# The n gate's sums in two alternating banks, merged chain-count copies, and a GRU step without 1 - z

**Trace summary.** The page is one execution under the profiler, slowest core; times in us unless marked ns, Lnnn a source line. Parts: engine busy times, 40 slices in busy tenths (PEclk is TensorE's granted clock), DMA queues, the critical chain, the costliest instruction groups (busy, mean ns, idle before and its releaser), DMA issues. The chain is left out here.

```text
span 298.9 us, 8081 instructions; the slowest of 8 cores (283.2 to 298.9 us)
## 1 busy us (share of the span) xinstructions
PE 275.0 (92%) x2095; PEld 255.9 (86%) x2095; DVE 217.4 (73%) x1055; ACT 210.6 (70%) x798; POOL 92.0 (31%) x211
## 2 busy tenths in 40 slices
PE   5799999999999999999999968998999989969774
PEld 4599998999898999999999957898999988968653
DVE  2489999999898998898999853455555557661852
ACT  1579897998899999999988753654646544527631
POOL 4245434447464644353443210000000003022630
PEclk9689999999999999999999995999999999979968
DMA  5987001211100000000000000000000000000002
GB/s 131 220 220 180 3 1 37 50 27 43 27 4 0 3 4 0 4 0 4 0 3 1 2 1 1 2 0 6 19 2 22 0 14 10 0 3 3 0 18 60
DMA packets 18911, 8.45 MB, mean 28 GB/s; under 512 B 4373, under 2 KB 18856, under 8 KB 18856
## 3 DMA queue, kind: packets, MB, share of 16 engines
q1 hardware_dynamic: 17892, 7.35, 10.2%
q10 hardware_dynamic: 964, 0.46, 0.6%
HBM read 6.37 MB, written 1.05 MB: 25 GB/s over the span
## 5 line engine op out<-in xcount | busy, mean ns | idle before, releaser
L1114 PE MATMUL bank<-xa_s,w_t 128*128 128x128 f32 x384 | 68.9, 287 | 0.7 <-DVE pre_s L855 0.3
L1114 PEld LDWEIGHTS bank<-xa_s,w_t 128*128 128x128 f32 x384 | 57.7, 200 | 2.3 <-DVE pre_s L855 0.8
L491 POOL TENSOR_TENSOR zw_s<-z_s,w_s 128x128 f32<-128x128 f32 x64 | 29.2, 456 | 67.4 <-ACT z_s L588 67.2
L1114 PE MATMUL bank<-w_s,w_t 128*128 128x128 f32 x258 | 43.9, 293 | 0.0
L1114 PEld LDWEIGHTS bank<-w_s,w_t 128*128 128x128 f32 x258 | 33.8, 191 | 1.5 <-DVE w_s L869 0.2
L602 ACT ACTIVATE h_a<-x_res,rs_a 128x128 f32<-128x128 f32 x64 | 30.8, 482 | 5.2 <-DVE rs_a L822 5.2
L700 ACT ACTIVATE r<-bank 128x128 f32<-128x128 f32 x40 | 11.1, 278 | 31.2 <-PE bank L1114 31.2
L849 DVE SCALAR_TENSOR_TENSOR hn_s<-bank,bcol,r_s 128x128 f32<-128x128 f32 x64 | 22.3, 349 | 11.1 <-ACT r_s L579 6.5
L1114 PE MATMUL bank<-m_s,w_t 128*128 128x128 f32 x126 | 27.3, 299 | 0.1
L457 POOL TENSOR_TENSOR rs_a<-rs_a,mhalf 128x2 f32<-128x2 f32 x32 | 25.6, 799 | 2.5
L1157 PE MATMUL bank<-pick,h_a 128*128 128x128 f32 x128 | 25.2, 280 | 0.0
(11 more groups left out here) (193 smaller groups left out, 760.7 us busy)
## 6 DMA issues: line engine op xcount, KB each, us to landing
x_res<-in_x_dram SPq DMA_DIRECT2D x15, 256.0 KB, 6.8
adj_s<-in_adj_dram SPq DMA_DIRECT2D x4, 128.0 KB, 7.2
adjn_scr<-low_s SPq DMA_DIRECT2D x1, 512.0 KB, 4.1
out_dram<-o_s SPq DMA_DIRECT2D x4, 128.0 KB, 2.1
h_own<-h_rows SPq DMA_DIRECT2D x24, 16.0 KB, 1.8
x_res<-in_x_dram SPq DMA_DIRECT2D x2, 128.0 KB, 3.5
w<-in_L_gnn_W_dram SPq DMA_DIRECT2D x2, 128.0 KB, 2.2
w_nat<-in_L_gnn_W_ih_dram ACTq DMA_DIRECT2D x1, 192.0 KB, 4.9
```

The lines of the kernel that those rows point to most:

```text
L491: g_.tensor_tensor(zw_s[:, :], z_s[:, :], w_s[:, t % 2, :], ALU.mult).then_inc(zo_done, 1)
L1114: return mm(out_, l, r, start=start, stop=True, skip_group_check=True)
```

**Old kernel.**

| what | value |
|---|---|
| time, median of 3 | 300.64 us (299.71 to 300.79) |
| time of the profiled execution | 300.87 us |
| span of its slowest core (core 3) | 298.9 us |
| spans of the 8 cores | 283.2 to 298.9 us |
| rounds in 90 to 150 us | 24 (2.5 us each) |
| busy in 120 to 150 us | PE 29.92, VectorE 27.09, ScalarE 29.19 us of 30 |
| busy in 150 to 180 us | PE 27.31, VectorE 24.05, ScalarE 22.14 us of 30 |
| granted TensorE clock, 30 to 180 us | 1.00 |

**Reference program.**

```python
h = relu(layernorm(x))
score = h @ pool_p / norm(pool_p)
vals, idx = top_k(score, k)                    # k = 128: all nodes, ordered by score
xin = h[idx] * tanh(vals)[:, None]
r = sigmoid(xin @ Wi_r.T + b + W @ Wh_r.T + b)
z = sigmoid(xin @ Wi_z.T + b + W @ Wh_z.T + b)
n = tanh(xin @ Wi_n.T + b + r * (W @ Wh_n.T + b))
W = (1.0 - z) * n + z * W                      # the next graph starts from this W
out = A @ (h @ W)
```

**Modification.** The n sums of even and odd steps go to two banks. The input product of n then waits only for the n gate of two steps ago, and in TensorE's order it moves from behind the gather and the chain counts to directly behind the r input product, ahead of `spread`. The second n bank was that of layer 0's output, which moves into the free quarter of the bank of the turned weights. ScalarE no longer computes `1 - z`: VectorE forms `m = (z - 1) * n`, the new state is `z * w - m`, and a negated copy of `W_hr` serves the product with m. The two lanes of a chain count are copied in one 256-column instruction (with one sum for both) in place of two. In VectorE's order `mean_rstd_a` and `mean_rstd_b` move behind `gate_n2`.

```diff
-                need(act, omz_done, t)
+                need(act, m_done, t)
                 a.activation(z_s[:, :], bZ[:, 0:P], ACT.Sigmoid, bias=z_bias[:, t:t + 1]).then_inc(z_done, 1)
-                act.wait_ge(z_done, t + 1)
-                need(act, m_done, t)
-                a.activation(omz_s[:, :], z_s[:, :], ACT.Copy, scale=-1.0, bias=1.0).then_inc(omz_done, 1)
...
-                    else:
-                        a.activation(power[:, lane, hop % 2, :], src, ACT.Copy, accum_out=found[:, lane, hop - FIRST_SWEEPS + 1, m:m + 1]).then_inc(s_pow[lane], 1)
+                else:
+                    a.activation(flat(power[:, hop % 2, :, :]), src, ACT.Copy,
+                                 accum_out=found[:, hop - FIRST_SWEEPS + 1, m:m + 1]).then_inc(s_pow, 1)
...
-                v.tensor_tensor(m_s[:, :], omz_s[:, :], n_s[:, :], ALU.mult).then_inc(m_done, 1)
+                v.scalar_tensor_tensor(out=m_s[:, :], in0=z_s[:, :], scalar=1.0, in1=n_s[:, :], op0=ALU.subtract,
+                                       op1=ALU.mult).then_inc(m_done, 1)
...
-                v.tensor_tensor(w_s[:, (t + 1) % 2, :], m_s[:, :], zw_s[:, :], ALU.add).then_inc(w_ready, 1)
+                v.tensor_tensor(w_s[:, (t + 1) % 2, :], zw_s[:, :], m_s[:, :], ALU.subtract).then_inc(w_ready, 1)
...
-            pipeline(ROUNDS, [(GRU, chain(gate_n)), (2, chain(second(mean_rstd_a))), (GRU + 6, own(mean_rstd_b)), (GRU, chain(gate_n2)), (6, chain(rank)), (0, chain(stats_a)),
+            pipeline(ROUNDS, [(GRU, chain(gate_n)), (GRU, chain(gate_n2)), (2, chain(second(mean_rstd_a))), (GRU + 6, own(mean_rstd_b)), (6, chain(rank)), (0, chain(stats_a)),
...
             def gru_in_n(t):
+                need(pe, pre_done, t - 1)
                 if t == 0:
                     pe.wait_ge(s_setp, 3)
-                need(pe, pre_done, t)
-                add(bN[:, 0:P], w_t[:, W_IH + 2, :], xa_s[:, t % XN, 0, :], True).then_inc(n_gi, 1)
+                add(bN[t % 2][:, 0:P], w_t[:, W_IH + 2, :], xa_s[:, t % XN, 0, :], True)
...
-                    add(bR[:, 0:P], w_t[:, W_HH, :], m_s[:, :]).then_inc(r_ps, 1)
+                    if t == 1:
+                        pe.wait_ge(s_neg, 1)
+                    add(bR[:, 0:P], whr_neg[:, :], m_s[:, :]).then_inc(r_ps, 1)
...
-            pipeline(ROUNDS, [(GRU, chain(gru_state)), (GRU, chain(gru_state_w)), (GRU - 1, chain(gru_in_r)), (6, chain(spread)),
-                             (7, chain(pick_rows)), (1, prep_chains), (GRU - 1, chain(gru_in_z)), (GRU - 1, chain(gru_in_n)),
+            pipeline(ROUNDS, [(GRU, chain(gru_state)), (GRU, chain(gru_state_w)), (GRU - 1, chain(gru_in_r)), (GRU - 1, chain(gru_in_n)), (6, chain(spread)),
+                             (7, chain(pick_rows)), (1, prep_chains), (GRU - 1, chain(gru_in_z)),
```

More of the change, by code:

```diff
@@ L82, in graph_layers @@
         w_t = sb("w_t", [P, 13, P])
+        whr_neg = sb("whr_neg", [P, P])
         w1 = sb("w1", [P, 2, P])
@@ L120, in graph_layers @@
         power = sb("power", [P, 2, 2, P], BF16)
-        found = sb("found", [P, LANES, len(MORE_SWEEPS), NBK])
+        found = sb("found", [P, len(MORE_SWEEPS), NBK])
         more_f = sb("more_f", [1, len(MORE_SWEEPS), NBK])
@@ L139, in graph_layers @@
         hn_s, pre_s, zw_s = sb("hn_s", [P, P]), sb("pre_s", [P, P]), sb("zw_s", [P, P])
-        omz_s, m_s = sb("omz_s", [P, P]), sb("m_s", [P, P])
+        m_s = sb("m_s", [P, P])
         wn_s = sb("wn_s", [P, 2, P])
@@ L177, in graph_layers @@
         s_flag = sem("flags_ready")
-        s_pow_ps, s_pow = [sem(f"power_product{i}") for i in range(2)], [sem(f"power_copied{i}") for i in range(2)]
+        s_pow_ps, s_pow = sem("power_products"), sem("powers_copied")
         s_cnt_ps, s_more, s_last = sem("chains_counted"), sem("more_ready"), sem("last_rows_ready")
@@ L189, in graph_layers @@
         r_done, z_done, n_done = sem("r_ready"), sem("z_ready"), sem("n_ready")
-        n_gi = sem("n_gate_input_sum")
+        xa_used = sem("gate_inputs_of_xa")
         hn_done, pre_done, zo_done = sem("hn_scaled"), sem("n_input_ready"), sem("zw_ready")
-        m_done, w_ready, omz_done = sem("omz_n_ready"), sem("w_ready"), sem("omz_ready")
+        m_done, w_ready, s_neg = sem("n_part_ready"), sem("w_ready"), sem("negated_weights")
         wt_ps, wn_sb = sem("w_new_turned"), sem("w_new_copied")
@@ L228, in graph_layers @@
         q_cb, q_o, o_st = sem("conv_biased"), sem("out_ready"), sem("out_stored")
-        bR, bZ, bN, bPrep, bSB, bXA, bW, bO = banks
+        bR, bZ, bN0, bPrep, bSB, bXA, bW, bN1 = banks
+        bN = (bN0, bN1)
         NB, NW3 = 9, 7
@@ L257, in graph_layers, with chain_hop @@
         CLEAR = 4
-        def chain_hop(t, lane):
+        def chain_hop(t):
             m, hop = divmod(t - CHAIN_AT, HOPS)
@@ L562, in copy_weights1 @@
                 act.wait_ge(s_wt_ps, 3)
-                a.activation(bcol[:, 0:6], bO[:, 0:6], ACT.Copy).then_inc(s_wt_sb, 1)
+                a.activation(bcol[:, 0:6], bN1[:, 0:6], ACT.Copy).then_inc(s_wt_sb, 1)
                 act.wait_ge(s_wt_sb, 2)
                 a.activation(w_s[:, 0, :], w_t[:, W_0, :], ACT.Copy).then_inc(w_ready, 1)
+                a.activation(whr_neg[:, :], w_t[:, W_HH, :], ACT.Copy, scale=-1.0).then_inc(s_neg, 1)
             def copy_weights2(t):
@@ L614, in copy_xa @@
                 act.wait_ge(xa_ps, t + 1)
-                need(act, n_gi, t - XN + 1)
+                need(act, xa_used, t - XN + 1)
                 need(act, out_ps, own_last(t - XN + 1))
@@ L632, in chain_copies @@
             def chain_copies(t):
[L634 to L644, removed]
-                    else:
-                        a.activation(power[:, lane, hop % 2, :], src, ACT.Copy, accum_out=found[:, lane, hop - FIRST_SWEEPS + 1, m:m + 1]).then_inc(s_pow[lane], 1)
+                m, hop = chain_hop(t)
+                if m is None:
+                    return
+                act.wait_ge(s_pow_ps, HOPS * m + hop + 1)
+                src = bPrep[:, 0:LANES * P]
+                if hop == 0:
+                    a.activation(flat(flag_t), src, ACT.Copy).then_inc(s_pow, 1)
+                elif hop < FIRST_SWEEPS - 1:
+                    a.activation(flat(power[:, hop % 2, :, :]), src, ACT.Copy).then_inc(s_pow, 1)
+                else:
+                    a.activation(flat(power[:, hop % 2, :, :]), src, ACT.Copy,
+                                 accum_out=found[:, hop - FIRST_SWEEPS + 1, m:m + 1]).then_inc(s_pow, 1)
             def copy_wn(t, g):
@@ L789, in biases @@
                     dve.wait_ge(s_setp, 2)
-                    v.tensor_scalar(z_bias[:, :], bN[:, P:P + T], bias[:, 1:2], None, ALU.add).then_inc(s_setp, 1)
+                    v.tensor_scalar(z_bias[:, :], bN0[:, P:P + T], bias[:, 1:2], None, ALU.add).then_inc(s_setp, 1)
             def biases1(t):
@@ L801, in r_biases @@
                     dve.wait_ge(s_spread, 3)
-                    v.tensor_copy(br_bc[:, :], bN[:, 0:P]).then_inc(s_rb, 1)
+                    v.tensor_copy(br_bc[:, :], bN0[:, 0:P]).then_inc(s_rb, 1)
             dve.wait_ge(s_const, 10)
@@ L848, in gate_n @@
                 dve.wait_ge(r_done, t + 1)
-                v.scalar_tensor_tensor(out=hn_s[:, :], in0=bN[:, P:2 * P], scalar=bcol[:, 5:6], in1=r_s[:, :],
+                v.scalar_tensor_tensor(out=hn_s[:, :], in0=bN[t % 2][:, P:2 * P], scalar=bcol[:, 5:6], in1=r_s[:, :],
                                        op0=ALU.add, op1=ALU.mult).then_inc(hn_done, 1)
@@ L854, in gate_n2 @@
                 need(dve, n_done, t)
-                v.scalar_tensor_tensor(out=pre_s[:, :], in0=bN[:, 0:P], scalar=bcol[:, 2:3], in1=hn_s[:, :],
+                v.scalar_tensor_tensor(out=pre_s[:, :], in0=bN[t % 2][:, 0:P], scalar=bcol[:, 2:3], in1=hn_s[:, :],
                                        op0=ALU.add, op1=ALU.add).then_inc(pre_done, 1)
@@ L859, in new_m @@
                 dve.wait_ge(n_done, t + 1)
-                dve.wait_ge(omz_done, t + 1)
+                dve.wait_ge(z_done, t + 1)
                 need(dve, r_ps, t + 1)
-                v.tensor_tensor(m_s[:, :], omz_s[:, :], n_s[:, :], ALU.mult).then_inc(m_done, 1)
+                v.scalar_tensor_tensor(out=m_s[:, :], in0=z_s[:, :], scalar=1.0, in1=n_s[:, :], op0=ALU.subtract,
+                                       op1=ALU.mult).then_inc(m_done, 1)
             def new_w(t):
@@ L868, in new_w @@
                 need(dve, z_ps, t)
-                v.tensor_tensor(w_s[:, (t + 1) % 2, :], m_s[:, :], zw_s[:, :], ALU.add).then_inc(w_ready, 1)
+                v.tensor_tensor(w_s[:, (t + 1) % 2, :], zw_s[:, :], m_s[:, :], ALU.subtract).then_inc(w_ready, 1)
             def x1(t, g):
                 dve.wait_ge(out_ps, g + 1)
-                v.tensor_tensor(x_of(g), x_of(g), bO[:, 0:P], ALU.add).then_inc(x1_done, 1)
+                v.tensor_tensor(x_of(g), x_of(g), bW[:, 3 * P:4 * P], ALU.add).then_inc(x1_done, 1)
             def stats_b(t, g):
@@ L928, in link_flags @@
```

(47 more changed lines are left out.)

**After the run.** Change in run time: +3.0%.

The changed kernel takes 309.68 us (median) against 300.17 us before: the ratio is 1.0302, with a 95% interval of 1.0254 to 1.0351. It is slower, by about 9 us. One of its four executions, 324.68 us, had the cores of one die at a lower granted clock; the ratio leaves it out, and the median counts it.

What follows compares the result with a forecast made beforehand. The prediction took a ring of nearly tied paths, no engine alone, to set the round of about 2.5 us. It summed 5.4 us more, less 1.5 from ScalarE, to +4 us: 304.5 us expected, between 297 and 309.

Steps and rivals of the forecast that it cites:

- The round as a ring of near ties: GRU rounds of about 2.5 us: paths through ScalarE and through TensorE and VectorE end almost together; no engine alone sets the pace.
- The late broadcast: TensorE's order: n input product ahead of score broadcast makes m 0.2 us later, the round about 2.59 us, adding 5.4 us.
- the mean round: GRU rounds before the change: mean taken as 2.5 us, so 2.59 us is 0.09 us more in some 60 rounds.
- ScalarE's relief: ScalarE: 1 - z taken off and chain-count copies merged in 28 rounds, together giving back 1 to 2 us.
- The sum: Whole kernel: 5.4 us more from the rounds, less 1.5 us from ScalarE, taken as +4 us.

**Why the prediction had the direction right and the size wrong.**

**Main cause.** The change is slower because two reorderings delay one instruction of VectorE, `rank`, and with it the product m behind it in VectorE's order, on which the next round of the serial chain waits. On TensorE the n input product now stands ahead of the score broadcast that `rank` reads, and on VectorE `mean_rstd_a` stands directly ahead of `rank`. With both orders put back and all the rest of the change kept, the kernel took 300.15 us, a ratio of 1.0016 (0.9988 to 1.0044) to the kernel before, against 1.0302 with the change as it is. With VectorE's order put back and the score broadcast alone moved in front of the n input product, it took 301.17 us (ratio 1.0106, 1.0037 to 1.0174).

**The round as a ring of near ties: right.** The prediction held that no engine sets the pace, and that m starts behind the tanh and behind `rank` at the same moment. In the changed kernel ScalarE is busy 199.0 instead of 210.6 us, and it spends the difference waiting: it idles for 18.1 us in front of the tanh, where it idled 2.8 us before.

**The late broadcast: right, and near in size, in part by luck.** The prediction said that the n input product, moved ahead of the score broadcast, delays m by 0.2 us, to 1.38 us behind the r sum, that a round becomes 2.59 us, and that this costs 5.4 us. In rounds that hold only this delay m starts 1.39 us behind the r sum (1.18 before), and the distance from one m to the next is mostly 2.58 to 2.59 us. The other part of the round, from m to the next r sum, absorbs the rest of the delay: it fell from 1.29 us in the mean to 1.20. The prediction took 1.35 us as its longest, but in the kernel before it reached 1.62. The luck is in the mean round: the prediction took 2.5 us, but from the first to the last m it was 2.53 us, with which the same 2.59 us would have given some 3.7 us. With the broadcast late and VectorE's order put back, the stage from the first to the last m took 164.4 us; with the broadcast early as well, 158.0: 6.4 us. When only the broadcast was moved in front of the early n product, the stage fell by 5.5 us, to 158.9. So it is the place of the broadcast, and not the early n product, that costs most.

**The step that failed, a missing term: VectorE's order.** The prediction did not count the move of `mean_rstd_a` behind `gate_n2` at all, so its sum put it at nothing. Before, this instruction of two numbers a partition stood between `gate_n` and `gate_n2`, where VectorE had to wait for its own result anyway, and it took 0.16 us in most rounds. In its new place it falls into GpSimd's multiply z * w. On core 6 of the changed kernel the two overlapped in 27 of the 28 cases between 24 and 170 us, and in 24 of these `mean_rstd_a` ended within 0.02 us of the multiply's end; 22 of them lasted 0.35 to 0.43 us. Most rounds that hold it take 2.71 to 2.73 us, and 2.59 with VectorE's order alone put back. Some of them were longer than that anyway, so that over all 28 of a core the mean rises only from 2.65 to 2.73 us. This adds 2.3 us to the stage (164.4 to 166.7); the kernel's time with VectorE's order alone put back, 307.40 us (ratio 1.0288, 1.0210 to 1.0366), does not tell the two apart. With TensorE's order put back and VectorE's kept (304.23 us, ratio 1.0151), it costs more, 4.7 us (158.0 to 162.7), as no late broadcast then covers part of it.

The Trainium skill, in "SBUF — State Buffer", section "SBUF: two separate sides", says that VectorE and GpSimd share a pair of SBUF ports that the one which starts first locks for the whole instruction, and that a VectorE instruction with two SBUF inputs contends for it with a GpSimd operation that reads SBUF. The traces agree. `mean_rstd_a` has two SBUF tensor inputs, and it ended with the multiply where the multiply had started first, in 24 of 25 cases of the changed kernel (in the other one the multiply had only 0.01 us left). Where it started before the multiply it was not held: 0.15 us in the two such cases of the changed kernel, 0.14 to 0.23 us in eight of the kernel before. Written as two instructions with one tensor input and a pointer scalar, in the same place, each took 0.20 to 0.21 us, and both ended while the multiply ran in 24 of 28 rounds. That form recovered 1.1 us of the stage; in the kernel's time (309.15 us) it could not be seen.

**The start of the stage: left out.** The prediction counted rounds alone. The first m starts at 20.5 instead of 19.1 us (median of the eight cores). In the three kernels with the late broadcast it started at 20.5 to 21.1 us, in the three others that were made from the change at 19.6 to 19.7. From core 0's timeline, the r sum of the first step and the broadcast behind it, first before the change and then after it:

```profile
13.48 0.42 PE L1118 MATMUL bank<-ident,br_bc 128*128 128x128 f32 x1
...
14.64 0.42 PE L1149 MATMUL bank<-ident,score 128*128 128x128 f32 x1
```

```profile
13.62 0.42 PE L1118 MATMUL bank<-ident,br_bc 128*128 128x128 f32 x1
...
14.83 0.28 DVE L789 TENSOR_SCALAR z_bias<-bank,bias 128x64 f32<-128x64 f32 x1
15.17 0.50 PEld L1114 LDWEIGHTS bank<-xa_s,w_t 128*128 128x128 f32 x2 [0.40 <-DVE z_bias L789]
...
15.76 0.42 PE L1149 MATMUL bank<-ident,score 128*128 128x128 f32 x1
```

From 1.16 us it becomes 2.14 us. The records of TensorE are 0.21 us apart here instead of 0.11, so that an additional product costs twice as much, and most of the rest is a wait in front of the first n product. That product waits until VectorE has set up `z_bias`, which ends at 15.11. It had the same wait before, but the broadcast then stood ahead of it. From the first r sum to the first m it takes 6.4 us instead of 5.6 (medians of the eight cores), and 5.2 to 5.6 in the three kernels with the early broadcast. The other part is that the first r sum itself starts later, at 14.2 instead of 13.7 us. It does so in all six kernels that hold the change, whatever their orders (14.2 to 14.9); why is open.

**ScalarE's relief: near in size, not shown to be ScalarE's.** The prediction gave back 1 to 2 us for the `1 - z` and the merged copies. With both orders put back the stage is 1.3 us shorter than before. The two n banks are in that figure too, and no run tells the parts apart. The whole kernel does not show it (ratio 1.0016): 0.6 us go to the later first m (19.7 instead of 19.1 us), and where the others go behind the stage is open, since the last part differs by more than that from core to core.

**The sum.** 6.4 us for the n input product ahead of the broadcast (5.5 of them for the place of the broadcast), 2.3 us for `mean_rstd_a` on top of it, 1.4 us at the start, less 1.3 us for what else the change does: 8.8 us, against some 9 measured. The stage's three terms are differences of a chain of kernels, from the changed one back to the one before, so they add up to its 7.4 us by construction; each is from one profiled execution of a kernel. The predicted 4 us had the first and the last of these terms only, and the upper end of its range, 309 us, lay just below the measured 309.68.

**What to carry to other kernels.**

When an in-order engine takes part in a ring of near ties, follow each moved instruction to the first instruction of another engine that waits for what now stands behind it; here 0.22 us of product in front of one broadcast lengthened almost every round. A small instruction is not free wherever it is put: between two dependent instructions it took 0.16 us, largely in time that was waited anyway, a slot later it took up to 0.43 us. Count every reordering of the diff, on every engine, before summing, and the filling of the pipeline as well as its rounds.

**What the runs showed of the hardware.**

A VectorE instruction on 128 x 2 numbers with two SBUF tensor inputs mostly took 0.16 us alone. Where a GpSimd multiply of 128 x 128 had started before it, it lasted until within 0.02 us of the multiply's end, up to 0.43 us, in 24 of 25 cases, and the instruction behind it on VectorE started only some 0.06 us before that end. Where it had started before the multiply, it was not held. `rank`, which reads one input from PSUM and one tensor from SBUF, was not held either: in the kernel before, 14 of the 57 between 24 and 170 us ran from start to end inside such a multiply, took their usual 0.34 to 0.35 us, and ended up to 0.08 us ahead of it.
